# A 256-step eigenvector recurrence beside attention: column strips of 32, and unrolled steps

### What is the reference?

```python
x = _layernorm(x + _L0_gnn_ref(x, W, adj))     # 4-head masked softmax attention
x = _layernorm(x + _L1_gnn_ref(x, adj, ...))   # relu(adj @ (x Wg0 + bg0)), the same with Wg1, LSTMs
x = _layernorm(x + _L2_gnn_ref(x, adj, ...))   # U = eigh(L_norm); U (relu((U^T x) W1 + b1) W2 + b2)
x = _layernorm(x + _L3_gnn_ref(x, adj, ...))   # softmax(mask(leaky(s1_i + s2_j))) @ (x W)
```

### What does the change do?

The projection and the Laplacian's product now come out as columns: each is split into products with 32 stationary columns that write to four strips of 32 partitions, with the vector repeated 32 times as the moving operand. The projection of the next step uses the matrix before its update, and a third product with `zw` adds what the update would have. The vector's copy as a row, and its square sum, come from products with the tile `framed` (minus the identity beside the vector itself). The update of `proj` moves to a second buffer: one half on VectorE, the other on ScalarE (`delta`) and GpSimd. Scores are issued for two heads together, the attention's products for four heads together. A window's tail is spread over two following windows, with its products in halves. The input is added to the attention's mean on VectorE in two halves. The loop of the stage is written out. Some tiles move, and semaphores of later stages are merged.

```diff
+        STRIDE = P + NB
+        framed = sb("framed", [P, 2, NB * STRIDE])
+        zc = framed[:, :, P:P + NB]
+        zw = sb("zw", [P, 1])
...
+        lanes = [ps[3], ps[6]]
+        newz = [bank[:, 0:WIDE + 1] for bank in lanes]
+        ROW = NB * (P + 1)
+        rows = [bank[:, P:P + ROW] for bank in lanes]
+        Ax = [bank[:, 388:388 + WIDE + 1] for bank in lanes[::-1]]
...
+        projs = [proj, U]
...
+        vcopy = [flat(t)[:, 0:NB * STRIDE] for t in (dia, off)]
+        vhalves = [t.rearrange("p (b n) -> p b n", b=NB)[:, :, 0:P] for t in vcopy]
...
-        T_AT = {4: 0, 10: 2, 11: 3, 12: 4, 13: 5, 14: 6}
...
+        WINDOWS = 2 * ITERS
...
-        def jobs(eng, phase):
-            phase(0, 0, tail=False)
-            with eng.Fori(0, PAIRS // 2 - 1) as r:
-                phase(r, 1)
-                phase(r + 1, 0)
-            phase(PAIRS // 2 - 1, 1, head=False)
+        def trailing(p, j):
+            return [(W, t) for W, t in ((p - 1, j), (p - 2, STEPS + j)) if 0 <= W < WINDOWS]
...
+                for b in range(NB):
+                    link(pool.tensor_scalar(framed[:, sp_, b * STRIDE:b * STRIDE + P], ident[:], -1.0, None, ALU.mult))
...
+            def project(k, sp_):
+                pool.wait_ge(lz_delta, k + 1)
+                pool.tensor_tensor(projs[1 - sp_][:, 1, :], projs[sp_][:, 1, :], delta[:], ALU.add).then_inc(lz_q1, 1)
...
+            def attention_mean(W, h):
+                s, i = W % 2, W // 2
+                if h == 0:
+                    dve.wait_ge(o_ps[s], i + 1)
+                    link(dve.reciprocal(ri[s][:], rs[s][:]))
+                    wait_from(dve, y_kept[s], i)
+                dve.tensor_tensor(flat(y[s])[:, h * NODES:(h + 1) * NODES].rearrange("p (a b) -> p a b", b=32),
+                                  head_b[:, h * NODES:(h + 1) * NODES].rearrange("p (a b) -> p a b", b=32),
+                                  bc(ri[s][:, 8 * h:8 * h + 8], 32), ALU.mult).then_inc(mean_rdy, 1)
...
+                if at in ((7, 1), (8, 1)):
+                    attention_mean(W, at[0] - 7)
+                if at in ((9, 0), (9, 1)):
+                    h = at[1]
+                    dve.wait_ge(xr_in[s], 16 * (W // 2) + 16)
+                    dve.wait_ge(mean_rdy, 2 * W + h + 1)
+                    dve.tensor_tensor(y[s][:, 2 * h:2 * h + 2, :], y[s][:, 2 * h:2 * h + 2, :], xr[s][:, 2 * h:2 * h + 2, :],
+                                      ALU.add).then_inc(summed, 1)
...
                 zk, rk, vrow = zc[:, sp_, :], scale[:, sp_:sp_ + 1], rows[sp_]
                 dve.wait_ge(lz_row, k + 1)
-                dve.wait_ge(lz_kept, k - sp_)
-                if sp_:
-                    dve.wait_ge(s_ps, v + 1)
-                    wait_from(dve, p_rdy, v - 1)
-                for b in range(NB):
-                    dve.tensor_tensor_reduce(junk[:, b * P:(b + 1) * P], vrow[:, b * P:(b + 1) * P], ident[:],
-                                             1.0, 0.0, ALU.mult, ALU.add, zc[:, sp_, b:b + 1]).then_inc(lz_vec, 1)
-                if sp_:
-                    highest(u, 0)
-                if tail_:
-                    tail(*before(i, s), (j, 0))
-                dve.wait_ge(lz_sq, k + 1)
-                inv_ready = D.inc(dve.reciprocal(rinv2[:], ssum[:]))
-                dve.tensor_scalar(rk.bitcast(mybir.dt.int32), ssum[:].bitcast(mybir.dt.int32), -0.5, RSQRT_BITS,
+                wait_from(dve, lz_kept, k - 1)
+                dve.tensor_copy(zk, newz[sp_][:, 0:NB]).then_inc(lz_vec, 1)
+                between(p, j)
+                dve.wait_ge(lz_norm, k + 1)
+                link(dve.tensor_reduce(size[:], vrow[:, P:P + NB], AX.X, ALU.add))
+                dve.reciprocal(rinv2[:], size[:]).then_inc(lz_inv, 1)
+                dve.tensor_scalar(rk.bitcast(mybir.dt.int32), size[:].bitcast(mybir.dt.int32), -0.5, RSQRT_BITS,
                                   ALU.mult, ALU.add).then_inc(lz_scale, 1)
-                dve.wait_ge(D.sem, inv_ready)
-                link(dve.tensor_scalar(w[:], zk, rinv2[:, 0:1], -1.0, ALU.mult, ALU.mult))
-                dve.scalar_tensor_tensor(proj[:, 0, :], vrow, w[:, 0:1], proj[:, 0, :], ALU.mult, ALU.add)
                 dve.wait_ge(lz_Ax, k + 1)
                 dve.wait_ge(lz_scale, k + 1)
-                dve.scalar_tensor_tensor(z[:], ps[5][:, 0:NB * P:P], rk, noise[:, :, bass.ds(k, 1)].rearrange("p b o -> p (b o)"),
+                dve.scalar_tensor_tensor(z[:], Ax[sp_][:, 0:NB], rk, noise[:, :, k:k + 1].rearrange("p b o -> p (b o)"),
                                          ALU.mult, ALU.add).then_inc(lz_z, 1)
-                dve.scalar_tensor_tensor(proj[:, 1, :], vrow, w[:, 1:2], proj[:, 1, :], ALU.mult, ALU.add).then_inc(lz_q, 1)
-                if sp_:
-                    link(highest(u, 1))
-                    dve.tensor_scalar(nmx[:, u % 2, :], mx[:, u % 2, :], -SCALE, None, ALU.mult).then_inc(m_rdy, 1)
-                if tail_:
-                    tail(*before(i, s), (j, 1))
-            def phase(i, s, tail=True):
+                dve.wait_ge(lz_z, k + 2)
+                dve.tensor_tensor_reduce(junk[:, 0:NB], z[:], zk, 1.0, 0.0, ALU.mult, ALU.add, zw[:]).then_inc(lz_zw, 1)
+                dve.wait_ge(lz_copy, k + 1)
+                dve.scalar_tensor_tensor(halves(projs[1 - sp_][:, 0, :]), vhalves[sp_], zk[:, 0:1],
+                                         halves(projs[sp_][:, 0, :]), ALU.mult, ALU.add).then_inc(lz_q0, 1)
...
+            def turned(W, u):
+                act.wait_ge(pT_ps, 8 * W + u + 1)
+                wait_from(act, o_acc, 2 * W + u // 4)
+                act.activation(flat(pT[u % 4]), pT_b[:], ACT.Copy).then_inc(pT_sb[u % 2], 1)
...
+                    act.wait_ge(lz_norm, k + 1)
+                    act.wait_ge(lz_inv, k + 1)
+                    wait_from(act, lz_q0, k - 1)
+                    act.activation(vcopy[sp_][:, 0:ROW], rows[sp_], ACT.Copy, scale=rinv2[:, 0:1]).then_inc(lz_copy, 1)
+                if weighed:
+                    weigh(W, u, 0)
+                if p < WINDOWS:
+                    act.wait_ge(lz_copy, k + 1)
+                    wait_from(act, lz_q1, k)
+                    act.activation(halves(delta[:]), vhalves[sp_], ACT.Copy, scale=zc[:, sp_, 1:2]).then_inc(lz_delta, 1)
...
-            def row(s, k):
-                for b, (ready, n) in enumerate(((lz_z, k + 1), (lz_q, k))):
-                    pe.wait_ge(ready, n)
-                    j = pe.matmul(rows[s], z[:, b:b + 1].to_broadcast([P, P]), proj[:, b, :], start=b == 0, stop=b == 1)
+            def deflate(s, k):
+                pe.wait_ge(lz_z, k + 1)
+                for h in range(NB):
+                    for b, lz_qb in enumerate((lz_q0, lz_q1)):
+                        if h == 0:
+                            wait_from(pe, lz_qb, k - 1)
+                        for c in range(4):
+                            at = h * P + 32 * c
+                            pe.matmul(newz[s][32 * c:32 * c + 32, h:h + WIDE], projs[1 - s][:, b, at:at + 32],
+                                      z[:, b:b + 1].to_broadcast([P, WIDE]), start=b == 0, stop=False)
+                    if h == 0:
+                        pe.wait_ge(lz_zw, k)
+                        pe.wait_ge(lz_copy, k)
+                    for c in range(4):
+                        j = pe.matmul(newz[s][32 * c:32 * c + 32, h:h + WIDE], vhalves[1 - s][:, h, 32 * c:32 * c + 32],
+                                      zw[:].to_broadcast([P, WIDE]), start=False, stop=True)
                 j.then_inc(lz_row, 1)
-            def laplacian(k, sp_):
+            def first_deflate():
+                pe.wait_ge(lz_z, 1)
                 for h in range(NB):
                     for b in range(NB):
-                        if h == 0:
-                            pe.wait_ge(lz_vec, 2 * k + b + 1)
-                        j = pe.matmul(ps[5][:, h * P:(h + 1) * P], laps[:, b, h * P:(h + 1) * P],
-                                      zc[:, sp_, b:b + 1].to_broadcast([P, P]), start=b == 0, stop=b == 1)
+                        for c in range(4):
+                            at = h * P + 32 * c
+                            j = pe.matmul(newz[0][32 * c:32 * c + 32, h:h + WIDE], projs[0][:, b, at:at + 32],
+                                          z[:, b:b + 1].to_broadcast([P, WIDE]), start=b == 0, stop=b == 1)
+                j.then_inc(lz_row, 1)
...
+                pe.wait_ge(lz_vec, k + 1)
+                for b in range(NB):
+                    j = pe.matmul(rows[sp_][:, b * (P + 1):(b + 1) * (P + 1)], zc[:, sp_, b:b + 1].to_broadcast([P, P]),
+                                  framed[:, sp_, b * (P + 1):(b + 1) * (P + 1)], start=True, stop=True)
+                j.then_inc(lz_norm, 1)
+                for h in range(NB):
+                    for b in range(NB):
+                        for c in range(4):
+                            at = h * P + 32 * c
```

(234 more changed lines are left out.)

322 lines of the change are left out of this document (113 added, 209 removed).

### Where does the old version spend its time?

How to read it: one execution, slowest core, us unless ns; L and a number is a source line. 1 busy time by engine, 2 the same in 40 slices (tenths; PEclk the granted TensorE clock), 3 DMA queues, 4 the chain that set the end, 5 groups by cost and what they waited for, 6 DMA issues and landing times.

```text
span 2672.1 us, 30861 instructions
## 1 busy us (share of the span) xinstructions
PE 1754.6 (66%) x7584; PEld 1156.0 (43%) x7584; DVE 1820.8 (68%) x7981; ACT 690.7 (26%) x1859; POOL 144.6 (5%) x428
## 2 busy tenths in 40 slices
PE   5999999998989999960253555566763001367665
PEld 3666666666666666640021223332221001256554
DVE  4665656665666666639899777666566887667876
ACT  2333333333333333310042321222211000023222
POOL 1000000000000000000000000000000000011111
PEclk9999999999999999975576877787886555678887
DMA  2000000000000000000000000000000000000000
GB/s 66 1 9 9 8 8 8 8 8 9 8 8 8 8 9 4 1 0 0 0 0 0 0 0 0 0 0 0 0 0 0 0 0 0 0 28 20 31 31 16
DMA packets 30879, 20.93 MB, mean 8 GB/s; under 512 B 1680, under 2 KB 27696, under 8 KB 30768
## 3 DMA queue, kind: packets, MB, share of 16 engines
q1 hardware_dynamic: 30768, 19.88, 2.4%
HBM read 11.49 MB, written 4.19 MB: 6 GB/s over the span
## 4 chain that ended last, share of the span: by engine, by line
PE 49%; DVE 32%; issue 13%; ACT 2%; POOL 2%; SPq 0%; DVEq 0%; DMA 0%; POOLq 0%; ACTq 0%
PE bank L1252 10%; PE bank L1243 9%; PE bank L1453 7%; DVE arena L745 7%; DVE rec L743 5%; PE bank L1319 5%; PE bank L1455 5%; PE bank L1345 4%; DVE arena L783 3%; PE bank L1307 2%; DVE junk L644 2%; DVE rec L780 2%; ACT arena L1174 2%; POOL rstd L387 1%; PE bank L1300 1%
## 5 line engine op out<-in xcount | busy, mean ns | idle before, releaser
L1453 PE MATMUL bank<-arena,wih 128*128 x504 | 339.2, 792 | 280.3 <-DVE arena L829 198.4
L644 DVE CUSTOM_DVE_ANT_0 junk<-bank,ident 128x128 f32<-128x128 f32 x512 | 129.7, 289 | 346.6 <-PE bank L1243 322.7
L1252 PE MATMUL bank<-zc,laps 128*128 128x128 f32 x2048 | 295.0, 286 | 79.1 <-DVE zc L644 79.0
L1252 PEld LDWEIGHTS bank<-zc,laps 128*128 128x128 f32 x2048 | 252.3, 192 | 151.7 <-DVE zc L644 149.6
L1453 PEld LDWEIGHTS bank<-arena,wih 128*128 128x128 f32 x504 | 112.0, 229 | 424.5 <-issue 415.3
L1243 PE MATMUL bank<-proj,z 128*128 128x256 f32 x1028 | 286.7, 402 | 0.8 <-DVE z L659 0.8
L745 DVE SCALAR_TENSOR_TENSOR arena<-rec,cb,arena 128x14 f32<-128x14 f32 x1270 | 239.4, 230 | 22.5
L1174 ACT ACTIVATE arena<-bank,bias 128x512 f32<-128x512 f32 (+1 forms) x252 | 140.8, 636 | 395.9 <-PE bank L1455 319.2
L743 DVE RECIPROCAL rec<-arena 128x28 f32<-128x28 f32 x635 | 207.1, 326 | 17.0
L1243 PEld LDWEIGHTS bank<-proj,z 128*128 128x128 f32 x1028 | 179.7, 192 | 80.2 <-DVE z L659 45.4
L1125 ACT ACTIVATE sq<-bank 128x256 f32<-128x256 f32 x256 | 98.1, 383 | 395.7 <-DVE zc L644 395.2
(11 more groups left out here) (373 smaller groups left out, 2712.3 us busy)
## 6 DMA issues: line engine op xcount, KB each, us to landing
arena<-in_x_dram SPq DMA_DIRECT2D x32, 256.0 KB, 2.9
arena<-arena SPq DMA_DIRECT2D x16, 256.0 KB, 2.4
out_dram<-arena SPq DMA_DIRECT2D x16, 256.0 KB, 2.3
adj_sb<-in_adj_dram SPq DMA_DIRECT2D x1, 256.0 KB, 3.3
w<-in_L_gnn_W_dram SPq DMA_DIRECT2D x1, 192.0 KB, 2.3
w<-in_L_gnn_W_dram SPq DMA_DIRECT2D x3, 64.0 KB, 2.1
wg<-in_L_gnn_Wg_dram SPq DMA_DIRECT2D x2, 64.0 KB, 2.1
bg<-in_L_gnn_bg_dram SPq DMA_DIRECT2D x2, 64.0 KB, 2.7
```

Of the source, the lines that this page charges most:

```text
L644: dve.tensor_tensor_reduce(junk[:, b * P:(b + 1) * P], vrow[:, b * P:(b + 1) * P], ident[:], 1.0, 0.0, ALU.mult, ALU.add, zc[:, sp_, b:b + ...
L1252: j = pe.matmul(ps[5][:, h * P:(h + 1) * P], laps[:, b, h * P:(h + 1) * P], zc[:, sp_, b:b + 1].to_broadcast([P, P]), start=b == 0, stop=b ...
L1453: j = pe.matmul(dst, wih[:, c, :], window(i, s, p_, nbat, nw, t), start=True, stop=t == 0)
```

### What were the times without the change?

| what | value |
|---|---|
| median of three runs | 2670.5 us |
| the profiled execution | 2673.88 us, span 2672.1 us |
| busy, share of the span | TensorE 66%, VectorE 68%, ScalarE 26%, GpSimd 5% |
| mean granted TensorE clock | 0.829 |
| end of the stage with the recurrence | near 1171 us |

### What did the forecast say?

TensorE was taken to bound the recurrence: 0.58 + 1.2 + 0.5 + 0.7 = 3.0 us, with 0.45 us of waits 3.45 against 4.42 a step, 248 us less; the tail gives back some 25: 2450 us, between 2310 and 2680.

### Faster or slower?

Faster: a run takes 12.0% less time than it did.

The changed kernel takes 2348.97 us, median of four runs (2348.21 to 2354.32), against 2671.41 us before in the same comparison: a ratio of 0.8797, 95% interval 0.8782 to 0.8813, 322 us less.

What follows compares the result with a forecast made beforehand.

Steps and rivals of the forecast that it cites:

- That TensorE bounds the step: Stage with the 256-step recurrence: TensorE sets the step time, about 4.08 of 4.42 us before; VectorE's chain stays below.
- The 40 small products at 1.2 us a step: Projection and Laplacian in strips, 80 matmuls: 2.9 us one after the other, 0.7 side by side, 1.2 estimated with switching.
- The two products that copy the vector to a row, at 0.58 us,: Two added products with the frame in each recurrence step, put at 0.29 us each.
- scores and attention at 0.5 us: Scores and attention products, issued in neighbouring strips, were to fall from 1.11 to about 0.5 us a step.
- The other 0.7 us a step, the turns, heads and tails that stay: The rest of TensorE's time in a recurrence step, assumed unchanged at 0.7 us.
- TensorE's sum: TensorE's forecast time per step after the change: 0.58 + 1.2 + 0.5 + 0.7 = 3.0 us.
- Waits of 0.45 us a step: Waits added to TensorE's 3.0 us in each recurrence step, making a step of 3.45 us.
- The tail over two windows: Spreading a window's tail over two windows was to cost some 25 us at the stage's end, against the gain.
- The rival of the forecast: Strips do not overlap: 5.3 us of TensorE a step, near 2970 us; slower by over 0.2% had chance 0.21.

### Why was the prediction right, and where its terms were off?

The forecast was 2450 us, within 2310 to 2680, faster; measured were 2349 us. The direction and the mechanism were right, and the gain was 322 us where 220 were forecast.

**Main cause.** TensorE bounds the stage with the recurrence, and products that use different strips of 32 rows or columns of its array run side by side. With the recurrence's products at full width and the vector repeated 120 times, at the same granted clock of 1.00, the changed kernel took 2636 us, 287 more. Some 23 us of that may be the longer repeat, an estimate from 4.14 us a step against 4.05 with 32. With both heads of a score group in one strip of rows, at the same count and size, it took 2406 us, 57 more. That the strips work side by side, and that the gain is not only the smaller size, shows in the trace: four attention matmuls from one strip took 1.05 us before, sixteen of the same shape from four strips 1.07 us after, and the Laplacian's small ones start in fours, mostly 6 to 7 ns apart, with a new four every 32 ns. No run put the recurrence's small products into one strip.

The Trainium skill, "TensorEngine Tiling (Array Packing)", Key Properties, says that different tiles can load weights and multiply in parallel; the trace agrees, with eight score matmuls in 1.13 us from two strips and in 1.99 us from one. The Trainium skill, "TensorEngine Tiling (Array Packing)", Theoretical Speedup, gives up to 4 for a side of at most 32; the Laplacian here went from 1.05 us at full width (120 moving columns) to 0.46, a factor of 2.3.

**That TensorE bounds the step** held: it was busy for 553.83 of 600 us before and 387.28 of 400 after. But the bound lay close to another. With the Laplacian alone in strips, the old kernel gained 66 us of a possible 179. TensorE's idle time rose by 0.22 us a step, some 57 us over the 256 steps: before the projection it now waited for VectorE's `z`, 15.1 us in 600, where it had not waited before. And the granted clock fell from 0.99 to 0.93, with the projection at 1.15 us a step instead of 1.11. The change takes the diagonal reads, and the half of the matrix's update that stood ahead of `z`, off VectorE's path to the next vector as well, and what it frees on TensorE shows as time: TensorE is hardly idle and its clock stays at 1.00. That the shorter path does this is argued from these rows; it was not tried alone.

**The 40 small products at 1.2 us a step** were put between 0.7 (all side by side) and 2.9 (one after the other). The chain has 29.2% of 3.03 us on them, 0.88 us; the mis-sized term is 0.3 us a step, some 80 us.

**The two products that copy the vector to a row, at 0.58 us,** take 0.47 by the chain, and **scores and attention at 0.5 us** take 0.38. Both terms were too high by a tenth of a microsecond.

**The other 0.7 us a step, the turns, heads and tails that stay, was the weakest step.** It came from subtracting groups' busy times from TensorE's; busy times of groups that overlap are counted in both. Added up, the busy times of these other groups were 188.7 / 182 = 1.04 us a step in the kernel before. By the chain of waits of the changed kernel the rest takes 39.5% of 3.03 us, 1.20 us a step, so this term was too low by 0.5 us and hid what the others overstated. TensorE's sum came out at 3.0 us, against 387.28 / 400 x 3.03 = 2.93 us busy as measured: that it fits so well is partly luck, as its terms missed in both directions.

**Waits of 0.45 us a step** were the term that was most too high: TensorE is idle for 12.7 of 400 us, 0.10 us a step. Two things were not in the sum. Before, TensorE stood idle for 62.7 us in 182 steps, 0.34 us a step, ahead of the Laplacian's product, until VectorE had read the columns off the diagonal; for the copy that took the place of these reads it stands idle for 7.5 us in 198 steps, 0.04 us each. And each of the six turns of the loop left all engines idle for some 2 us, with a granted clock of 0.50 for 3.4 or 6.8 us behind five of them; written out, there is neither. Together the turns cost some 25 us, an estimate, and part of the 0.34 us lies in them. What the loop is worth by itself was read from the trace, not tested alone.

**The tail over two windows** was to give back 25 us. From the last Laplacian to the first product behind the stage it takes 32.2 us after against 29.9 before: 2.3 us.

**The rival of the forecast**, strips that do not overlap and a time near 2970 us, did not come about. Full width, 128 stationary columns with 32 moving ones, came close to it or above (3016 to 3353 us), for a different reason: the clock stayed at its lower level for most of the stage.

Whether the input's sum on VectorE in halves matters was not tried; it is 10.9 us of 600 on that engine and on no line of the chain shown.

### What carries over to other kernels?

Where TensorE bounds and a product has a vector on one side, or only 32 rows or columns, try it in strips of 32 and let neighbours use different ones; judge it by a group's busy time, since the mean of one matmul shows latency. The order of the loops mattered little here, the choice of the strip much. Look at the chain beside it in the same change: with the Laplacian alone in strips, 66 of 179 us showed as time.

### What was not expected of the hardware?

Exchanging the loops so that products of one strip stand next to each other in the program changed the time by 0 us for the attention and 15 us for the recurrence. Score matmuls of the two strips still started in pairs, 13 to 14 ns apart instead of 6 to 7. The trace does not name the product behind a matmul, so it stays open whether TensorE starts them out of order or the program was arranged when built.

The kernel with 128 stationary and 32 moving columns took the times of the lower clock level, 1.2 GHz (scores 670 ns each, as in the kernel before at a granted clock of 0.50), for most of the recurrence. Why its clock stayed there is open. With 120 moving columns the same instructions took 400 ns at a granted clock of 1.00, and the whole kernel 2636 us instead of over 3016.
